# A polynomial of degree 4 for the inverse square root of the norms, in place of two iterations

**Profiler page.** How to read it: one execution, slowest core, us unless ns; L and a number is a source line. 1 busy time by engine, 2 the same in 40 slices (tenths; PEclk the granted TensorE clock), 3 DMA queues, 4 the chain that set the end, 5 groups by cost and what they waited for, 6 DMA issues and landing times.

```text
span 484.4 us, 6571 instructions
## 1 busy us (share of the span) xinstructions
PE 445.4 (92%) x2074; PEld 310.8 (64%) x2074; DVE 413.2 (85%) x1435; ACT 372.7 (77%) x483; POOL 13.9 (3%) x19
## 2 busy tenths in 40 slices
PE   7697999999899999999899999999999999789991
PEld 5465665756575666565666665667466756788991
DVE  5988889995989699879897987899799878978897
ACT  3988877889887988898889988899888726668106
POOL 0000000000000000000000000000000013030000
PEclk9987999999999999999999999999999999899997
DMA  8100000000100000001000000000011011000003
GB/s 289 60 2 0 22 3 0 0 2 0 45 0 2 22 0 1 1 0 45 1 1 1 1 1 0 1 1 1 0 45 44 0 44 45 1 0 24 1 23 131
DMA packets 5361, 10.40 MB, mean 21 GB/s; under 512 B 848, under 2 KB 1872, under 8 KB 5328
## 3 DMA queue, kind: packets, MB, share of 16 engines
q1 hardware_dynamic: 5040, 9.47, 5.9%
q10 hardware_dynamic: 288, 0.52, 0.4%
HBM read 7.90 MB, written 2.10 MB: 21 GB/s over the span
## 4 chain that ended last, share of the span: by engine, by line
DVE 40%; PE 33%; ACT 19%; issue 6%; DMA 1%; SPq 0%; ACTq 0%; DVEq 0%
DVE stats L770 7%; PE tile L1268 6%; PE tile L1226 5%; PE tile L1222 5%; PE tile L1223 5%; PE tile L1249 4%; ACT nt L398 3%; DVE nt L777 3%; DVE y L911 3%; ACT y L364 3%; ACT y L369 2%; PE tile L1339 2%; PE tile L1328 2%; ACT aa L383 2%; DVE y L916 2%
## 5 line engine op out<-in xcount | busy, mean ns | idle before, releaser
L1249 PE MATMUL tile<-h,w 128*128 128x512 f32 x256 | 113.9, 595 | 0.9 <-ACT h L390 0.7
L1222 PE MATMUL tile<-xh,wh 128*128 128x512 f32 x224 | 97.9, 437 | 6.5 <-DVE xh L793 3.4
L1223 PE MATMUL tile<-xh,wl 128*128 128x512 f32 x224 | 89.5, 399 | 0.0
L1249 PEld LDWEIGHTS tile<-h,w 128*128 128x128 f32 x256 | 47.4, 190 | 54.8 <-issue 51.7
L390 ACT ACTIVATE h<-tile,vec 128x1024 f32<-128x1024 f32 x64 | 71.2, 1117 | 14.0 <-PE tile L1226 13.3
L1226 PE MATMUL tile<-xl,wh 128*128 128x512 f32 x224 | 71.6, 401 | 1.1 <-DVE xl L799 0.4
L398 ACT ACTIVATE nt<-tile,work 128x128 f32<-128x128 f32 x140 | 50.7, 482 | 14.7 <-DVE work L734 14.6
L1222 PEld LDWEIGHTS tile<-xh,wh 128*128 128x128 f32 x224 | 42.9, 192 | 25.4 <-DVE xh L793 5.3
L770 DVE BATCH_NORM_STATS2 stats<-tile 128x6 f32<-128x128 f32 x256 | 52.9, 282 | 0.0
L1226 PEld LDWEIGHTS tile<-xl,wh 128*128 128x128 f32 x224 | 41.8, 189 | 13.9 <-DVE xl L799 3.1
L1223 PEld LDWEIGHTS tile<-xh,wl 128*128 128x128 f32 x224 | 43.0, 192 | 9.1 <-issue 2.2
(11 more groups left out here) (177 smaller groups left out, 676.2 us busy)
## 6 DMA issues: line engine op xcount, KB each, us to landing
x<-x_t SPq DMA_DIRECT2D x7, 512.0 KB, 4.1
out_r<-x SPq DMA_DIRECT2D x8, 256.0 KB, 2.0
raw_u<-layers SPq DMA_DIRECT2D x4, 256.0 KB, 3.3
w<-layers SPq DMA_DIRECT2D x4, 256.0 KB, 3.5
raw_a<-layers SPq DMA_DIRECT2D x4, 192.0 KB, 2.8
x<-x_t ACTq DMA_DIRECT2D x2, 256.0 KB, 3.8
wo<-layers SPq DMA_DIRECT2D x4, 64.0 KB, 4.4
fc<-fc_t SPq DMA_DIRECT2D x1, 256.0 KB, 6.2
```

The costliest lines, as they stand in the source:

```text
L1222: pe.matmul(dst, wh[:, w0:w0 + P], xh[:, part(n, p, at)], start=True, stop=False)
L1223: pe.matmul(dst, wl[:, w0:w0 + P], xh[:, part(n, p, at)], start=False, stop=False)
L1249: mm = pe.matmul(dst, w2[:, (t - 1) // 2 % 2, j * P:(j + 1) * P], h[:, p, j * PAIR + at:j * PAIR + at + BANK], start=(j == 0), stop=(j == ...
```

**Starting point.**

- median of three runs: 485.68 us
- span of the profiled execution: 484.4 us
- instructions in it: 6571
- TensorE busy with products and transposes: 445.4 us, 92%
- VectorE busy: 413.2 us, 85%
- ScalarE busy: 372.7 us, 77%
- GpSimd busy: 13.9 us, 3%
- moved by DMA: 10.40 MB

**Computes.**

```python
for i in range(4):
    q, k, v = x @ Wq[i] + bq[i], x @ Wk[i] + bk[i], x @ Wv[i] + bv[i]
    Q, K = elu(q) + 1.0, elu(k) + 1.0
    KV, Ksum = einsum('nsh,nsh->nh', K, v), sum(K, axis=1)
    V = Q * KV[:, None, :] / (Q * Ksum[:, None, :] + 1e-06)
    a = gelu(gelu(V @ Wo[i] + bo[i]))
    x = ln(a + x, ln1_s[i], ln1_b[i])
    f = gelu(gelu(x @ W1[i] + b1[i]) @ W2[i] + b2[i])
    x = ln(f + x, ln2_s[i], ln2_b[i])
```

**Modification.** The guess stays. The three instructions that follow form the guess's square and its product with the variance, and now carry another constant. In place of the two iterations, which ran one after the other on the corrected guess, come two quadratics of that one product `f`: `f * (f + Q1)` goes into the variance's column, `f * (f + Q2)` into the column SHIFT, both with no wait between them. Then the guess is multiplied by the first quadratic plus a constant, and the result by the second plus a constant. A norm issues seven instructions here and not eight; the counts of the semaphores follow.

```diff
 RSTD, SHIFT, MEAN, VAR, A, B = range(6)
 NCOLS = 6
-MOMENT_STEPS = 14
-HIDDEN_STEPS = 13
+MOMENT_STEPS = 13
+HIDDEN_STEPS = 12
+
+GUESS = float(0x5F3759DF)
+LEAD = 0.27406114657921316
+Q1, C1 = -4.24202129, 5.26541438
+Q2, C2 = -0.90348907, 1.70680696
@@ moments
-                    dve.wait_ge(done, base + 10)
+                    dve.wait_ge(done, base + 9)
@@ rsqrt_of
-                    dve.scalar_tensor_tensor(f, f, -0.5 * (0.375 * scale) ** 0.2, v, ALU.mult, ALU.mult).then_inc(done, 1)
+                    dve.scalar_tensor_tensor(f, f, (LEAD * scale) ** 0.25, v, ALU.mult, ALU.mult).then_inc(done, 1)
                 for done, base, (out, side, m, v, f, r), scale in values:
                     dve.wait_ge(done, base + 3)
-                    dve.scalar_tensor_tensor(r, f, 1.5 * (0.375 * scale) ** 0.2, r, ALU.add, ALU.mult).then_inc(done, 1)
+                    dve.scalar_tensor_tensor(v, f, Q1 * (LEAD * scale) ** 0.25, f, ALU.add, ALU.mult).then_inc(done, 1)
+                    dve.scalar_tensor_tensor(side, f, Q2 * (LEAD * scale) ** 0.25, f, ALU.add, ALU.mult).then_inc(done, 1)
                 for done, base, (out, side, m, v, f, r), scale in values:
                     dve.wait_ge(done, base + 4)
-                    dve.tensor_tensor(f, r, r, ALU.mult).then_inc(done, 1)
-                for done, base, (out, shift, m, v, f, r), scale in values:
-                    dve.wait_ge(done, base + 5)
-                    dve.tensor_tensor(f, f, v, ALU.mult).then_inc(done, 1)
+                    dve.scalar_tensor_tensor(r, v, C1 * (LEAD * scale) ** 0.5, r, ALU.add, ALU.mult).then_inc(done, 1)
                 for done, base, (out, side, m, v, f, r), scale in values:
                     dve.wait_ge(done, base + 6)
-                    dve.scalar_tensor_tensor(f, f, -10.0 / 3 * (0.375 * scale) ** 0.4, f, ALU.add,
-                                             ALU.mult).then_inc(done, 1)
-                for done, base, (out, shift, m, v, f, r), scale in values:
-                    dve.wait_ge(done, base + 7)
-                    dve.scalar_tensor_tensor(out, f, 5.0 * (0.375 * scale) ** 0.8, r, ALU.add, ALU.mult).then_inc(done, 1)
+                    dve.scalar_tensor_tensor(out, side, C2 * (LEAD * scale) ** 0.5, r, ALU.add, ALU.mult).then_inc(done, 1)
```

More of the change, by code:

```diff
@@ L736, in rsqrt_of @@
             def rsqrt_of(values):
-                for done, base, (out, shift, m, v, f, r), scale in values:
+                for done, base, (out, side, m, v, f, r), scale in values:
                     dve.wait_ge(done, base)
-                    dve.tensor_scalar(r.bitcast(I32), v.bitcast(I32), -0.5, float(0x5F3759DF), ALU.mult,
+                    dve.tensor_scalar(r.bitcast(I32), v.bitcast(I32), -0.5, GUESS, ALU.mult,
                                       ALU.add).then_inc(done, 1)
-                for done, base, (out, shift, m, v, f, r), scale in values:
+                for done, base, (out, side, m, v, f, r), scale in values:
@@ L753, in rsqrt_of @@
+                for done, base, (out, side, m, v, f, r), scale in values:
                     dve.wait_ge(done, base + 4)
-                    dve.tensor_tensor(f, r, r, ALU.mult).then_inc(done, 1)
-                for done, base, (out, shift, m, v, f, r), scale in values:
-                    dve.wait_ge(done, base + 5)
-                    dve.tensor_tensor(f, f, v, ALU.mult).then_inc(done, 1)
-                for done, base, (out, shift, m, v, f, r), scale in values:
-                    dve.wait_ge(done, base + 6)
-                    dve.scalar_tensor_tensor(f, f, -10.0 / 3 * (0.375 * scale) ** 0.4, f, ALU.add,
-                                             ALU.mult).then_inc(done, 1)
@@ L762, in rsqrt_of @@
-                for done, base, (out, shift, m, v, f, r), scale in values:
-                    dve.wait_ge(done, base + 7)
-                    dve.scalar_tensor_tensor(out, f, 5.0 * (0.375 * scale) ** 0.8, r, ALU.add, ALU.mult).then_inc(done, 1)
+                    dve.scalar_tensor_tensor(r, v, C1 * (LEAD * scale) ** 0.5, r, ALU.add, ALU.mult).then_inc(done, 1)
+                for done, base, (out, side, m, v, f, r), scale in values:
+                    dve.wait_ge(done, base + 6)
+                    dve.scalar_tensor_tensor(out, side, C2 * (LEAD * scale) ** 0.5, r, ALU.add, ALU.mult).then_inc(done, 1)
```

**Forecast.** No engine is full; the last chain passes between VectorE (40%), TensorE (33%) and ScalarE (19%). Savings at the places on the path sum to 4.86 us, taken from 485.68 to give 480.8, range 479.0 to 482.9.

**Outcome.** The kernel now needs 1.4% less time.

The kernel after takes 478.83 us in the median of four runs (478.41 to 479.31), the kernel before 485.69 (484.8 to 485.93): ratio 0.9863, 95% interval 0.9847 to 0.9878, a gain of 6.86 us or 1.4%. Forecast were 480.8 and a gain of 4.86, with 479.0 as the low end of the range.

The account below looks back on a forecast made before the run.

Parts of the forecast that it names:

- 1, t=0: First call of t=0, ahead of rows that idle TensorE waits for: all 0.40 us count; second call nothing.
- 4, t=3, 5: At t=3 and 5 L916 follows L383, which doesn't move, so VectorE's saving only lengthens its wait: 0.
- 10 and 11, last "g", "z": Near the end: last "g" call 0.40 us, "z" pair 0.28, last "z" call 0.16; earlier "g", "z" and "h" calls hidden.
- The price of a call: On VectorE, guess to SHIFT: one norm 1.21 us in place of 1.61, two norms 1.34 in place of 1.62.
- The rival of full steps: Every VectorE instruction costs a full 0.20 us step, even independent ones: gain 0.9 us, time 484.8; chance 0.04.
- Step 2: Three calls of t=1: TensorE's products cover most of the first two and all of the third; 0.15 us.
- Step 3: At t=2, 4, 6 a two-norm call and a one-norm call are on the path: 0.68 us each, 2.04 together.
- Step 11: "z" pair 0.28 us; last "z" call only 0.16 of 0.40, as ScalarE's sixteen instructions are next to be late.
- Steps 5 to 7: Last call of each t hidden, t=7 and first outer norm hidden (five calls), outer norm (0, 0) 0.40 us.
- Step 9: Outer norms (1, 0) and (1, 1), in succession on VectorE: 0.75 us of 0.80, a few hundredths lost to ScalarE.
- Step 8: Pair of norm "2" at t=8: GpSimd's hold on VectorE's L748 stays, the steps after it shorten: 0.28 us.
- the clock gives more: Shorter TensorE waits may keep its clock from falling, around 39 to 45 or 414.4 to 417.6: 478.2 to 479.5; chance 0.14.

Follow-up runs that it names:

- step_wait: Kernel after, but the second quadratic waits for the first's signal; median 481.64 us, ratio 0.9923 to the kernel before.
- before_again: The kernel before, unaltered, profiled a second time; 485.8 us in one run.
- before_warm_t0: The kernel before with twelve unread products of constants in TensorE's idle time at t=0; median 483.13 us, ratio 0.9961.
- only_t8_poly: Old two iterations everywhere except the pair of norm 2 at t=8, which has the new polynomial; median 484.29 us, ratio 0.9989 to the kernel before.
- even_two: Kernel after with the old two iterations in the two-norm call and the one behind it at t=2, 4, 6; 480.68 us, ratio 0.9909 to before.
- hidden_two: Kernel after with the old two iterations in the calls forecast as hidden (21 norms); median 479.32 us, ratio 0.9883 to the kernel before.

**Why the prediction was right, and where it was not.**

The change is worth 6.3 us of the span, by the sections as by the runs at the same clock, and 5.9 us of the time; the two comparisons of times, 6.86 and 5.45, scatter around that. By the steps, sections before less sections after:

| step | forecast | measured |
|---|---|---|
| 1, t=0 | 0.40 | 0.49 (with the constant products in both) |
| 2, t=1 | 0.15 | 0.55 |
| 3, t=2, 4, 6 | 0.68 each | 0.71, 1.07, 0.73 |
| 4, t=3, 5 | 0 | 0.03, 0.02 |
| 5 to 7, last calls, t=7, (0, 0) | 0.40 | 0.52 |
| 8, pair at t=8 | 0.28 | 0.25 to 0.34 |
| 9, (1, 0) and (1, 1) | 0.75 | 0.80 |
| 10 and 11, last "g", "z" | 0.84 | 1.12, and 0.01 lost at the end |
| sum | 4.86 | 6.34 (step 8 at 0.31) |

- **The price of a call** was right, from the doubled L741 alone: 1.21, and 1.32 against 1.34. (The kernel before had the case of the quadratics too: L709 to L711, which wait for nothing between them, start at 216.28, 216.37 and 216.45 in t=4.) The rival of full steps was wrong: it would have had seven steps of 0.20 in a call for one norm, and even step_wait stays at 1.29.
- **Step 2 failed.** The first two calls of t=1 gave the 0.15 that were forecast (0.55 less 0.40), the third call all of its 0.40. I took TensorE's products beside it as cover. In steps 3 and 5 I had asked which wait of VectorE's own swallows the saving; here I didn't. The pattern of t=2 to 6, with its L787 that waits, doesn't hold in t=1.
- **Step 3** was right in t=2 and 6. In t=4 0.38 more were gained at a place that the prediction left out. VectorE's row in the kernel before, then the same instruction in the kernel after:

```profile
240.08 1.23 DVE L799 TENSOR_TENSOR xl<-x,xh 128x1024 fp32r<-128x1024 f32 x1 [0.47 <-DVE xh L793]
```

```profile
236.68 1.23 DVE L799 TENSOR_TENSOR xl<-x,xh 128x1024 fp32r<-128x1024 f32 x1
```

  This wait of 0.47 comes once, in t=4 alone, and at the same place in before, before_again, before_warm_t0 and only_t8_poly, never in the others. In even_two, where the old calls stand ahead of it in t=4, it is absent (47.94, as t=2's 47.95). So it isn't the length of the calls; it goes with the list of instructions. The trace has a lead. In those four a load of 8192 bytes of instructions (queue 14 among the DMA's packets) begins 0.64 to 0.95 us behind the start of this L799, in the ten others the next one begins 5.5 to 7.2 us behind it. Other loads of this queue whose place moves with VectorE's list, as those at 198.56 and 277.76 in the kernel before (201.38 and 289.25 after), come without such a wait. So a load at a bad moment is possible, and not shown; no experiment moved it alone.
- **Step 11 was undersized.** Of the last "z" call I counted 0.16, up to the end of ScalarE's sixteen, but the marks show 0.44 for it (1.12 - 0.40 - 0.28), so all of it. In the kernel after ScalarE is the next to be late, as the step said, but later than it said: its starts, not its ends, set when the next can begin. The rows, with L739 at 472.05:

```profile
466.22 7.41 ACT L449 ACTIVATE x<-y,work_z 128x128 f32<-128x128 f32 x19 [15.11 <-DVE work_z L739]
...
472.39 0.86 ACT L449 ACTIVATE x<-y,work_z 128x128 f32<-128x128 f32 x2
```

  Sixteen starts take 6.17 (472.39 - 466.22), not 6.26. The seventeenth now comes 0.34 behind L739 in place of 0.20 (480.16 behind 479.96), so 0.14 were lost on ScalarE; but the section from SHIFT to the end, with the write to memory in it, grew by 0.01 only. From ScalarE's last end to the end of the span it is 2.47 in place of 2.59; why that is stays open.
- **Steps 5 to 7** were 0.12 low: in hidden_two 0.09 of it is the calls of t=7 and (0, 1), which I had at nothing. Step 9's loss of 0.05 to ScalarE didn't come. Step 8 was right with its reason: GpSimd (405.17, 2.40 us) holds VectorE's L754 again (405.25, 2.42), so the meeting wasn't dissolved. In these two profiles it came 0.07 earlier behind the guess, which adds to the 0.28.
- **The rival "the clock gives more"** named 478.2 to 479.5, and the time is 478.83. Yet it isn't what happened in the main: at the same clock the gain is 6.3 of span and 5.9 of time. Of the 2.0 us that the forecast lacked in the first comparison, 1.5 are steps 2, 3 (t=4), 11 and small ones; 0.4 go off again around the span; by subtraction 0.9 are left, and which executions had longer low stretches is the likely reason, since the runs differ by that much. That the time came within 0.2 of the range is in part luck. In the profiles, 7.9 of span less 6.3 leaves 1.6 for the clock: the profile of before had the longer low stretch in t=0 and one in t=8 that the profile of after lacks.
- **The start of the sum.** "The runs lie 0.4 to 1.3 above that span" compared other executions with the profiled one. A run of before lies 1.8 above its own span; a span of 484.4 goes with a time of 486.2 (as in one run, 486.19) and not with 485.68. The forecast doesn't rest on it, since the gain was taken off the median time.

**To carry to other kernels.**

Count the depth of the dependent chain, not the instructions: on these 128x8 columns a dependent step cost 0.20 us and an independent instruction 0.08 (which four quadratics in a row, in a call for two norms, do make felt). Whether a call is hidden is decided by the next wait behind it on its own engine, read for each place, the first and last rounds too, and not by a busy neighbour. Where the clock makes runs scatter by more than a step is worth, cut the span at fixed marks and compare sections over two profiled executions of each kernel. Then compare times too: here 0.36 us lay outside the span.

**What the runs showed of the hardware.**

- The same kernel gets longer or shorter stretches at the lower clock from one execution to the next (t=0 of before: 0.52 and 0.76 over 39 to 46), which moves its time by 1 to 2 us. With products of constants in TensorE's waits two of the three were absent, and the median was 1.6 us lower (477.23 against 478.83, not measured side by side) with a range of 0.47 us over four runs, in place of up to 3.4.
- A wait of 0.47 us, without a partner on any engine, sits at one instruction of one instruction list and is there in each profile of it; edits elsewhere in the list removed it (even_two, for one). A load of instructions begins within 1 us of it each time.
- VectorE instructions of 0.17 us start 0.20 us apart where each waits for the one before, and 0.07 to 0.09 apart where none waits; one added wait made a call 0.08 longer (1.21 to 1.29).
- What lies outside the span differs between kernels: 1.75 to 1.86 us (before), 2.11 to 2.22 us (after), each the same from run to run.
